# A transformer block with deformable convolution on one core: the Gelu last in its slot, the second MLP product a slot later, local convolution in 11 of 21 slots

## The chip, the cores and the metric

The kernel runs on one core of a Trainium2 chip. The time is that of the device for one execution, in microseconds. A core has five engines with a queue each: TensorE (PE, matrix products, with PEld for its weight loads), VectorE (DVE), ScalarE (ACT), GpSimd (POOL) and SyncE (SP, which issues the transfers here). Each works through its queue strictly in order and waits for the others at semaphores.

## The reference, cut to what matters

Sixteen images of 128 channels and 56x56 pixels pass through two layers, all in 32-bit floats.

```python
# layer 0
x = x + dwconv3x3(x, pos_w, pos_b)
y = ln(x, ln1_g, ln1_b)
qkv = y @ qkv_w + qkv_b                      # q, k, v of 128 channels each
# 49 windows of 8x8 pixels; each attends to the 4 windows whose mean keys fit best (topk), 4 heads
o = attention(q_window, k_of_4_windows, v_of_4_windows)
o = (o + dwconv5x5(v, lepe_w, lepe_b)) @ wo_w + wo_b
x = x + o
z = ln(x, ln2_g, ln2_b)
x = x + gelu(z @ mlp_w1 + mlp_b1) @ mlp_w2 + mlp_b2     # hidden width 384
# layer 1
gate = sigmoid(relu(w_atten @ mean(x)))
offset_feat = relu(w_off @ [relu(w_fsm @ (x + x * gate)), 2 * feat_up])
dy, dx, mask = conv3x3(offset_feat, w_offmask)          # 72 sampling points per pixel
out = relu(deformable_conv3x3(feat_up, dy, dx, mask, w_dcn) + b_dcn) + x
```

## The kernel before, in words

The work of an image is cut in two halves. Layer 0 and the offset features are the first (`xi` in the code), the deformable part is the second (`di`). While the first half of image i runs, the second half of image i-1 runs beside it on the same engines. There are 17 bodies, the first without a second half and the last without a first half, so 15 have both.

A body has 28 tiles of two pixel rows (112 pixels), and each tile has Q = 9 slots (q = 0 to 8). That makes 252 slots. A slot is a stretch of code that each engine passes in its own queue; there is no barrier between slots, only semaphores. In every slot TensorE builds sampled windows (`windows`, L1045, 32 passes), VectorE weighs them with the row weights (`weigh`, L1613), and ScalarE turns the distances of the sampling columns into hats (L1262 and L1266), three slots ahead of their use. By q a tile adds: turning the samples (L1020, `copy_samples` L1309), the 3x3 product (`deform`, L1059) in q = 5 and 6, the offset convolution (L1003) in q = 7, 8 and 0, and turning the columns (L1009) in q = 2. The windows of a slot wait until the weighing two slots before is done, since there are two banks.

The first half is hung into these slots by number. The attention of one of the 49 windows takes three slots: scores (L920), maxima (L1536), exponentials (L1211), turn of the probabilities (L929), their copy (L1218), the product with v (PV, L944), scaling of the heads (L1541, L1543). Behind the attention, each of the 7 bands of 8 pixel rows has BSL = 21 slots of its own, from slot P0 on. `post_step` gives the band b and the step k in it. Steps 0 to 9 are the output product, the second layer norm and the MLP: k = 0 adds the local convolution, 1 the output product, 2 and 3 the norm, 4 to 6 the three parts of the first MLP product with their copies to `hid` on ScalarE (L1233), 7 the Gelu over all of `hid` (L1236, with a table load ahead and another behind, L1237), 8 the second MLP product (L974) on TensorE and the residual (L1576) on VectorE, 9 the store of the band by SyncE (L580). All of them, and the local convolution too, use one bank, `bank_post`.

The local convolution (`lepe`, 25 taps, L1554 and L1557) of the next band runs on VectorE in the LSL slots ahead of that band's k = 0. `lepe_taps` spreads the 25 taps over them. Behind the last band the residual is followed by the sum over the image for the gate (`pooled`, L1581, at slot G0) and the gate itself.

Within a slot ScalarE's order is set in `body`: column distances, exponentials, offset work, then `x_slot` with the step of the band, then the copy of the samples, a mask step and the column hats. TensorE's order is: windows and sample turns, PV, scores, offset convolution, column turn, 3x3 product, then the step of the band, then the turn of the probabilities.

## Time and profile before

| what | value |
|---|---|
| three runs | 12480.57, 12480.58, 12499.51 us |
| median | 12480.58 us |
| the profiled execution | 12499.66 us |
| its span | 12497.8 us |
| mean granted TensorE clock | 0.932 |
| chain of work that ended last | PE 43%, DVE 13%, issue 12%, DVEq 9%, ACT 8%, SPq 5%, POOLq 4% |
| DMA | 1394.44 MB, mean 112 GB/s |

All durations below come from the one profiled execution. It took 19 us more than the median, and as long as the slowest of the three runs. The span is counted from its first instruction; the rest of its time lies around it. In the list of waits a row reads: who waited, for whom, microseconds in total, how many times, the longest. In a timeline a row starts with the start and the duration in microseconds; what stands in square brackets is how long the engine had been idle ahead of it and who ended that. Rows of the same kind that follow on each other are merged into one with a count. In a table of stretches the clock is in parts of TensorE's full speed.

### The profile page before, as it was taken

How to read it: one execution, taken by the hardware profiler on the slowest of the kernel's cores; microseconds unless marked ns; L12 is line 12 of the kernel's file. 1: busy time of each engine (PE TensorE's matmuls, PEld its weight loads, DVE VectorE, ACT ScalarE, POOL GpSimd, SP SyncE). 2: the span in 40 equal slices, each digit the busy share in tenths (PEclk: the TensorE clock that was granted, in tenths of full speed). 3: DMA queues.
4: the chain of work that ended last, by engine and by line, in shares of the span. 5: the costliest groups of instructions: out<-in, count | busy, mean ns of one | idle time of the engine just before them, and what ended most of it. 6: DMA issues, size and time to landing. Idle time of an engine off the chain costs nothing.

```text
span 12497.8 us, 500766 instructions
## 1 busy us (share of the span) xinstructions
PE 10355.3 (83%) x187900; PEld 7789.2 (62%) x187900; DVE 7809.1 (62%) x11604; ACT 8591.7 (69%) x19604; POOL 6689.4 (54%) x6048
## 2 busy tenths in 40 slices
PE   3678888888888888888888888888888888882888
PEld 2346666666666666666666666666666666661667
DVE  6456667566666756666675665666576566751754
ACT  1347777777777777777777777777777777771777
POOL 0025555646555564655556465555656556566578
PEclk8779999999999999999999999999999999996999
DMA  4234444444444444444444444444444444441444
GB/s 136 57 77 117 116 116 117 113 117 114 116 118 116 115 112 118 113 114 116 114 113 118 117 114 115 115 116 111 117 117 113 117 116 114 114 115 40 112 122 117
DMA packets 1841852, 1394.44 MB, mean 112 GB/s; under 512 B 1036640, under 2 KB 1828960, under 8 KB 1836960
## 3 DMA queue, kind: packets, MB, share of 16 engines
q1 hardware_dynamic: 1834468, 1356.64, 42.6%
q8 instruction: 1549, 25.38, 0.9%
q14 instruction: 1227, 10.05, 0.3%
q0 software_dynamic: 4608, 2.37, 0.1%
HBM read 1182.07 MB, written 176.18 MB: 109 GB/s over the span
## 4 chain that ended last, share of the span: by engine, by line
PE 43%; DVE 13%; issue 12%; DVEq 9%; ACT 8%; SPq 5%; POOLq 4%; POOL 3%; DMA 2%; ACTq 1%
PE windows L1045 9%; PE bank_small L1003 6%; DVE bank_post L1557 6%; DVEq L1556 5%; PE bank_small L1059 5%; PE windows L1020 4%; DVE prod L1613 3%; PE bank_post L974 3%; PE bank_scores L920 2%; DVEq L1542 2%; POOLq L701 2%; ACT hats L1262 2%; PE bank_post L970 2%; PE bank_scores L929 1%; SPq L540 1%
## 5 line engine op out<-in xcount | busy, mean ns | idle before, releaser
L1613 DVE TENSOR_TENSOR prod<-windows,wy 128x640 f32<-128x640 f32 x4032 | 3289.4, 819 | 2718.5 <-PE windows L1020 2006.7
L700 POOL TENSOR_TENSOR prod<-prod 128x768 f32<-128x768 f32 x1344 | 2453.9, 1826 | 3956.6 <-DVE prod L1613 3954.8
L1045 PEld LDWEIGHTS windows<-fx,hats 64*56 64x56 f32 x129024 | 2574.8, 131 | 1406.5 <-issue 1310.7
L1045 PE MATMUL windows<-fx,hats 64*56 64x80 f32 x129024 | 3255.3, 240 | 191.0 <-issue 61.8
L1262 ACT ACTIVATE hats<-hats,cst 128x448 f32<-128x448 f32 x4032 | 2659.5, 660 | 345.4 <-DMA hats<-sample_columns 293.4
L1266 ACT ACTIVATE hats<-hats 128x448 f32<-128x448 f32 x4032 | 2293.6, 569 | 0.8
L1557 DVE SCALAR_TENSOR_TENSOR bank_post<-xpad,lepw,bank_post 128x448 f32<-128x448 f32 x2688 | 1850.1, 688 | 221.8 <-issue 0.4
L1003 PE MATMUL bank_small<-wom,ofp 128*128 128x216 f32 x8064 | 1757.3, 355 | 79.7 <-ACT rt L1316 77.2
L702 POOL TENSOR_TENSOR prod<-prod 128x384 f32<-128x384 f32 x1344 | 1495.7, 1113 | 192.9 <-issue 1.9
L705 POOL TENSOR_TENSOR val<-prod 128x384 f32<-128x384 f32 x1344 | 1437.7, 1070 | 268.6 <-issue 224.1
L1003 PEld LDWEIGHTS bank_small<-wom,ofp 128*128 128x128 f32 x8064 | 1437.1, 194 | 140.7 <-issue 101.9
L1309 ACT ACTIVATE valt<-windows 128x224 f32<-128x224 f32 (+1 forms) x2240 | 753.9, 337 | 1089.7 <-DVE prod L1613 1037.0
L1020 PE MATMUL windows<-cst,val 128*128 128x128 f32 x4032 | 960.4, 312 | 249.6 <-POOLq L793 243.3
L1059 PE MATMUL bank_small<-valt,wdcn 128*128 128x112 f32 x8064 | 1110.8, 285 | 8.6 <-issue 7.0
L1059 PEld LDWEIGHTS bank_small<-valt,wdcn 128*128 128x128 f32 x8064 | 1046.8, 201 | 54.5 <-issue 15.0
L920 PE MATMUL bank_scores<-ksel,qbd 128*128 128x256 f32 x3136 | 890.9, 409 | 188.7 <-DVE ob L1543 88.9
L1211 ACT ACTIVATE pr<-bank_scores,nmx 128x256 f32<-128x256 f32 x1568 | 655.4, 470 | 438.2 <-DVE nmx L1536 436.7
L1507 DVE SCALAR_TENSOR_TENSOR xw<-xpad,posw,xw 128x896 f32<-128x896 f32 (+1 forms) x395 | 729.1, 1846 | 36.4 <-issue 0.5
L920 PEld LDWEIGHTS bank_scores<-ksel,qbd 128*128 128x128 f32 x3136 | 567.6, 201 | 290.3 <-issue 218.7
L1020 PEld LDWEIGHTS windows<-cst,val 128*128 128x128 f32 x4032 | 435.6, 144 | 478.4 <-POOLq L793 240.6
L929 PE MATMUL bank_scores<-cst,pr 128*128 128x128 f32 x3136 | 522.6, 292 | 248.8 <-ACT pr L1211 248.8
L681 POOL TENSOR_SCALAR pxy<-pxy 128x72 f32<-128x72 f32 x448 | 180.4, 403 | 1013.7 <-DVE pxy L1598 865.4
(197 smaller groups left out, 12188.5 us busy)
## 6 DMA issues: line engine op xcount, KB each, us to landing
hats<-sample_columns SPq DMA_DIRECT2D x2688, 294.0 KB
ksel<-k_windows SPq DMA_DIRECT2D x3136, 32.0 KB
vsel<-v_windows SPq DMA_DIRECT2D x3136, 32.0 KB
fx<-map_columns SPq DMA_DIRECT2D x64, 420.0 KB
xpad<-in_x SPq DMA_DIRECT2D x17, 1568.0 KB, 11.1
q_windows<-qb SPq DMA_DIRECT2D x112, 224.0 KB, 2.8
k_windows<-kb SPq DMA_DIRECT2D x112, 224.0 KB, 3.3
v_windows<-vb SPq DMA_DIRECT2D x112, 224.0 KB, 3.2
```

The costliest lines, as they stand in the source:

```text
L700: pool.tensor_tensor(v[:, :, 0:n], v[:, :, 0:n], v[:, :, n:2 * n], ALU.add)
L702: pool.tensor_tensor(v[:, :, 0], v[:, :, 0], v[:, :, 1], ALU.add)
L705: pool.tensor_tensor(val[t % 2][:, g * GS * CG:(g + 1) * GS * CG].rearrange("p (s c) -> p s c", c=CG), v[:, :, 0], v[:, :, 2 if n == 3 els ...
L920: mm = pe.matmul(bank_of(w)[:, h * 256:(h + 1) * 256], qbd[:, j, 2 * h:2 * h + 2, :].rearrange("p h q -> p (h q)"), ksel[s][:], start=True ...
L1003: mm = pe.matmul(bm[:, 0:3 * S], ofp[:, at:at + TP], wom[:, k, :], start=(k == 0), stop=(k == KK - 1))
L1020: mm = pe.transpose(bank[:, k % 2, SPARE:SPARE + 128], val[t % 2][:, k * 128:(k + 1) * 128], ident)
L1045: last[h] = pe.matmul(o[XP * part:XP * part + W], hat[:, W * part:W * (part + 1)], fx[XP * h:XP * h + XP, g, row:row + WR, :].rearrange("p ...
L1059: mm = pe.matmul(bm[:, 216:216 + PX], wdcn[:, k, :], valt[t % 2][:, k, :], start=(k == 0), stop=(k == KK - 1))
L1262: act.activation(chunk(n, c), chunk(n, c), ACT.Abs, bias=const("xneg")).then_inc(s_cab, 1)
L1266: act.activation(chunk(n, c), chunk(n, c), ACT.Relu, scale=-1.0, bias=1.0).then_inc(s_hat, 1)
L1557: dve.scalar_tensor_tensor(out=olv, in0=v, scalar=lepw[:, k:k + 1], in1=olv, op0=ALU.mult, op1=ALU.add)
L1613: dve.tensor_tensor(o, x, w.unsqueeze(3).to_broadcast([128, 2, CP * WR, CG]), ALU.mult).then_inc(s_wm, 1)
```

## The change

Four things change together. `gelu` becomes a function of its own, and ScalarE calls it at the end of slot k = 7, behind the copy of the samples, the mask step and the column hats. The second MLP product and the residual move from k = 8 to k = 9. SyncE's store of the band moves from k = 9 to k = 10, and the gate's first slot G0 by one. The local convolution gets LSL = 11 slots instead of 12, so it begins at k = 10. The tile of 112 pixels stays as it is.

```diff
-G0 = P0 + 6 * BSL + 8
+G0 = P0 + 6 * BSL + 9
...
-LSL = BSL - 9
+LSL = BSL - 10
...
         def post_step(n):
             m = n - P0
-            if 0 <= m < NB * BSL and m % BSL <= 9:
+            if 0 <= m < NB * BSL and m % BSL <= 10:
...
                 b, k = post_step(n)
-                if k == 9:
+                if k == 10:
                     sp.wait_ge(s_xm, cnt(i, NB, b + 1))
...
-                elif k == 8:
+                elif k == 9:
                     pe.wait_ge(s_gl, cnt(i, NB, b + 1))
...
-                elif k == 7:
-                    act.drain()
-                    act.activation(hid[:], hid[:], ACT.Gelu).then_inc(s_gl, 1)
-                    act.preload_act_table_set(exp_set)
+
+            def gelu(i):
+                act.drain()
+                act.activation(hid[:], hid[:], ACT.Gelu).then_inc(s_gl, 1)
+                act.preload_act_table_set(exp_set)
...
                         if hi is not None:
                             column_hats(hi, hg, q % CPG)
+                        if xi is not None and post_step(t * Q + q)[1] == 7:
+                            gelu(xi)
...
-                elif k == 8:
+                elif k == 9:
                     dve.wait_ge(s_po, cnt(i, 8 * NB, 8 * b + 8))
```

Three places show how the queues change, all in the loop's body in band 1, where k = 7 is q = 3. First TensorE, from the windows of slot k = 8 on; L974 is the second MLP product. Before:

```order
L1045 MATMUL windows<-fx,hats 56x80 x16
L974 MATMUL bank_post<-hid,w 128x448 x3
L926 REGISTER_ALU
L929 MATMUL bank_scores<-cst,pr 128x128 x4
L1033 REGISTER_ALU
L1045 MATMUL windows<-fx,hats 56x80 x16
L1020 MATMUL windows<-cst,val 128x128 x2
L920 MATMUL bank_scores<-ksel,qbd 128x256 x2
L1059 MATMUL bank_small<-valt,wdcn 128x112 x5
```

And now:

```order
L1045 MATMUL windows<-fx,hats 56x80 x16
L926 REGISTER_ALU
L929 MATMUL bank_scores<-cst,pr 128x128 x4
L1033 REGISTER_ALU
L1045 MATMUL windows<-fx,hats 56x80 x16
L1020 MATMUL windows<-cst,val 128x128 x2
L920 MATMUL bank_scores<-ksel,qbd 128x256 x2
L1059 MATMUL bank_small<-valt,wdcn 128x112 x5
L974 MATMUL bank_post<-hid,w 128x448 x3
```

The product stood ahead of the turn of the probabilities (L929) and now stands behind the next slot's windows, sample turns, scores and first half of the 3x3 product.

Next ScalarE in slot k = 7, from the exponentials on. Before:

```order
L1211 ACTIVATE pr<-bank_scores,nmx 128x256 x2
L1286 ACTIVATE pxy<-pxy 128x72
L1236 ACT_TABLE_LOAD
L1236 ACTIVATE hid<-hid 128x1344
L1237 ACT_TABLE_LOAD
L1288 REGISTER_ALU
L1289 ACTIVATE pxy<-pxy 128x72
L1265 REGISTER_ALU
L1266 ACTIVATE hats<-hats 128x448
L1262 ACTIVATE hats<-hats,cst 128x448
```

And now (lines behind the change count one more, L1289 is L1290):

```order
L1211 ACTIVATE pr<-bank_scores,nmx 128x256 x2
L1287 ACTIVATE pxy<-pxy 128x72
L1289 REGISTER_ALU
L1290 ACTIVATE pxy<-pxy 128x72
L1266 REGISTER_ALU
L1267 ACTIVATE hats<-hats 128x448
L1237 ACT_TABLE_LOAD
L1237 ACTIVATE hid<-hid 128x1344
L1238 ACT_TABLE_LOAD
L1263 ACTIVATE hats<-hats,cst 128x448
```

A mask step and the column hats are now ahead of the first table load; the next slot still begins behind the second.

Last VectorE, from the weighing of slot k = 8 on; L1576 (now L1579) is the residual. Before:

```order
L1613 TENSOR_TENSOR prod<-windows,wy 128x640
L1602 TENSOR_SCALAR flag<-bank_small 1x1
L1575 REGISTER_ALU
L1576 SCALAR_TENSOR_TENSOR xw<-bank_post,cols,xw 128x448
L1658 REGISTER_ALU
L1609 REGISTER_ALU
L1613 TENSOR_TENSOR prod<-windows,wy 128x640
L1554 TENSOR_SCALAR bank_post<-xpad,lepw,cols 128x448
L1557 SCALAR_TENSOR_TENSOR bank_post<-xpad,lepw,bank_post 128x448
L1535 REGISTER_ALU
L1536 TENSOR_REDUCE nmx<-bank_scores 128x2
```

And now:

```order
L1616 TENSOR_TENSOR prod<-windows,wy 128x640
L1605 TENSOR_SCALAR flag<-bank_small 1x1
L1661 REGISTER_ALU
L1612 REGISTER_ALU
L1616 TENSOR_TENSOR prod<-windows,wy 128x640
L1578 REGISTER_ALU
L1579 SCALAR_TENSOR_TENSOR xw<-bank_post,cols,xw 128x448
L1538 REGISTER_ALU
L1539 TENSOR_REDUCE nmx<-bank_scores 128x2
```

The residual is behind the weighing of slot k = 9, and that slot has no taps of the convolution any more. With 11 slots, the slots k = 10 to 20 have 2, 2, 2, 3, 2, 2, 2, 3, 2, 2 and 3 taps; with 12, the slots k = 9 to 19 had 2 each and k = 20 had 3.

## Rows read from the trace of the kernel before

**Rows 1.** the page's first part: busy time and share of each engine
```profile
PE 10355.3 (83%) x187900; PEld 7789.2 (62%) x187900; DVE 7809.1 (62%) x11604; ACT 8591.7 (69%) x19604; POOL 6689.4 (54%) x6048
```

**Rows 2.** the waits of the whole span: total us, times, longest
```profile
DVE xw L1576 <- PE bank_post L974: 561.7, 112, 15.6
...
PE bank_post L974 <- ACT hid L1236: 249.5, 112, 3.7
```

**Rows 3.** groups by line: count, busy us, mean ns, idle before
```profile
L974 PE MATMUL bank_post<-hid,w 128*128 128x448 f32 x672 | 388.3, 729 | 249.5 <-ACT hid L1236 249.5
...
L1236 ACT ACTIVATE hid<-hid 128x1344 f32<-128x1344 f32 x112 | 148.1, 1323 | 1.3
```

**Rows 4.** timeline, band 0 of one image (kind A): start, us
```profile
5473.85 2.52 PE L974 MATMUL bank_post<-hid,w 128*128 128x448 f32 x6 [1.91 <-ACT hid L1236]
...
5476.21 0.60 PE L929 MATMUL bank_scores<-cst,pr 128*128 128x128 f32 x4
...
5478.78 0.26 ACT L1271 ACTIVATE pxs<-bank_small 72x112 f32<-72x112 f32 x1 [0.64 <-PE bank_small L1009]
...
5480.55 0.81 DVE L1613 TENSOR_TENSOR prod<-windows,wy 128x640 f32<-128x640 f32 x1
...
5480.60 0.43 PE L944 MATMUL bank_scores<-pt,vsel 128*32 128x64 f32 x16 [1.21 <-ACT pt L1218]
```

**Rows 5.** timeline, band 1 of the same image (kind B)
```profile
5532.54 0.83 ACT L1211 ACTIVATE pr<-bank_scores,nmx 128x256 f32<-128x256 f32 x2
...
5533.59 1.28 ACT L1236 ACT_TABLE_LOAD   x1
...
5536.26 4.85 PE L974 MATMUL bank_post<-hid,w 128*128 128x448 f32 x6 [3.65 <-ACT hid L1236]
...
5537.52 0.26 ACT L1289 ACTIVATE pxy<-pxy 128x72 f32<-128x72 f32 x1
5537.69 0.56 ACT L1266 ACTIVATE hats<-hats 128x448 f32<-128x448 f32 x1
...
5538.15 0.65 ACT L1262 ACTIVATE hats<-hats,cst 128x448 f32<-128x448 f32 x1
...
5541.15 0.68 DVE L1576 SCALAR_TENSOR_TENSOR xw<-bank_post,cols,xw 128x448 f32<-128x448 f32 x1 [7.49 <-PE bank_post L974]
...
5541.69 0.78 PE L1045 MATMUL windows<-fx,hats 64*56 64x80 f32 x32
...
5544.41 0.38 SPq L580 DMA_DIRECT2D x_after_mlp<-xw  x1
...
5544.74 0.78 PE L1045 MATMUL windows<-fx,hats 64*56 64x80 f32 x32
...
5545.31 0.68 DVE L1536 TENSOR_REDUCE nmx<-bank_scores 128x2 f32<-128x512 f32 x1
...
5546.10 0.82 DVE L1613 TENSOR_TENSOR prod<-windows,wy 128x640 f32<-128x640 f32 x1
```

**Rows 6.** timeline, band 2 of the same image (kind C)
```profile
5601.95 2.52 PE L974 MATMUL bank_post<-hid,w 128*128 128x448 f32 x6 [0.95 <-ACT hid L1236]
...
5607.88 0.78 PE L1045 MATMUL windows<-fx,hats 64*56 64x80 f32 x32
...
5609.20 0.82 DVE L1613 TENSOR_TENSOR prod<-windows,wy 128x640 f32<-128x640 f32 x1
```

**Rows 7.** timeline, band 6 of the same image
```profile
5855.35 4.22 PE L974 MATMUL bank_post<-hid,w 128*128 128x448 f32 x6 [1.97 <-ACT hid L1236]
...
5860.38 3.42 DVE L1581 TENSOR_REDUCE pool<-xw 128x1 f32<-128x3136 f32 x1
```

**Rows 8.** busy us of each engine, granted clock, in two stretches
```profile
5483.59:5511.60 28.01, 23.79 (x509) 19.59 (x505) 26.05 (x45) 19.28 (x47) 13.85 (x13) 1.00 0.44 114
5536.26:5541.10 4.84, 4.84 (x7) 2.28 (x8) 0.00 (x0) 3.71 (x7) 0.00 (x0) 0.50 0.42 119
```

**Rows 9.** timeline of VectorE, slot 20 of band 0
```profile
5509.47 2.21 DVE L1557 SCALAR_TENSOR_TENSOR bank_post<-xpad,lepw,bank_post 128x448 f32<-128x448 f32 x3
```

## The prediction

> **What bounds the kernel now.** I read the page first. TensorE is busy 83% of the span and no other engine over 69% [rows 1], so no engine is saturated as a whole and the order inside a slot decides. An image takes 252 slots, so the changed places must be read slot by slot. The list of waits names the place: in all 112 bands TensorE's second MLP product (L974) waits for the Gelu, 249.5 us in sum, and VectorE's residual waits for that product, 561.7 us [rows 2]. The groups by line give the prices: a Gelu of 1323 ns, with a table load of 1.28 us on each side [rows 5], and six passes of the product at a mean of 729 ns [rows 3]. That mean hides two prices, as the timelines show. I call slot k the k-th slot of a band's 21. Bands differ by where k=7 falls in the 9-slot tile of the deformable part, and there are four kinds: bands 0 and 3 (A) [rows 4], 1 and 4 (B) [rows 5], 2 and 5 (C) [rows 6], and band 6, which has no attention and no convolution behind it [rows 7].
>
> In B the timeline shows windows done, then a gap of 3.65 us in front of the product, which then takes 4.85 us [rows 5]. The granted clock over it is 0.50, the lower of the two levels (1.2 GHz) [rows 8]. In A the gap is 1.91 us and the product takes 2.52 us [rows 4]; in C 0.95 us and again 2.52 us [rows 6]. Band 6 has a gap of 1.97 us and 4.22 us of product [rows 7]. So what is lost to the Gelu is: A 1.9, B 3.65+2.33, C 0.95, band 6 1.97+1.7 us.
>
> The second thing to see is behind it. In the slots k=10 to 20 VectorE is the bound: in 28.01 us it is busy 26.05 us with 45 instructions [rows 8], which leaves 0.04 us at each instruction and no wait. TensorE is busy 23.8 of these 28 us, so it has little room but some.
>
> **The change, part by part.** *Gelu last in slot 7.* No instruction is added. ScalarE's order in the slot turns: the sample copy, the mask step and the column hats go ahead of the table load. In B these are L1289 (0.26) and L1266 (0.56), which overlap: from L1289's start to the next slot's first instruction, L1262, it is 5538.15-5537.52=0.63 us [rows 5]. A and C move the same hats and a sample copy, and I take 0.6 for them too. So the Gelu ends 0.6 us later and slot 8 of ScalarE begins when it did. Nothing is lost on ScalarE, and what it did late in the slot (the sample copy, which frees TensorE's next windows) comes 3.9 us earlier.
>
> *Product one slot later.* It is now behind slot 8's turn of the probabilities, slot 9's windows, and in slot 9 whatever else the tile wants there.
>
> B: the probabilities are ready at 5532.54+0.83=5533.4 [rows 5], the turn takes 0.6 [rows 4], so windows of slot 9 start at 5534.0 and not at 5541.69. From these windows to the next ones the trace has 5544.74-5541.69=3.05 us [rows 5] (windows, sample turns, scores, first half of the 3x3 product), so the product is reached at 5537.05. The Gelu ends at 5533.59+0.63+1.28+1.32+0.05, about 5536.9: no wait. With a gap-free TensorE I take the price of A, 2.52 us, of which 2.4 pass before the next windows: 5539.4. VectorE does the residual (0.68) and the maxima (0.68) [rows 5] and weighs slot 10 at about 5541.0, where it did at 5546.10 [rows 5]: 5.1 us earlier.
>
> A: ScalarE is the limit there. Its chain from the Gelu on is unbroken but for 0.64 us in which it waited for TensorE's column turn [rows 4]; this turn now runs ahead of the product, so the 0.64 us go. The PV product needs the copied probabilities and moves from 5480.60 to about 5479.95. The product starts at about 5474.6 (Gelu 0.6 later than 5473.85, and TensorE with its windows, scores and column turn done by then) and ends at 5477.1; VectorE weighs slot 10 at 5478.5 instead of 5480.55, but in slot 11 it must scale the heads from that PV and weighs it at 5481.6 instead of 5483.59 [rows 4, 8]: 2.0 us earlier.
>
> C: TensorE is full but for the 0.95 us, and gets to the product a slot after 5601.95, when the Gelu is long done. Windows of slot 10 come 0.95 us earlier than 5607.88; VectorE's residual is now directly ahead of the maxima, which costs 0.3 of it, and it weighs slot 10 0.6 us earlier than 5609.20 [rows 6].
>
> Band 6: slots 8 and 9 now both give their windows before the wait, and the product starts at about 5856.0, 0.6 us later than 5855.35. VectorE weighs slot 9 in the wait (0.82 us saved) and only then does the residual and the 3.42 us sum for the gate [rows 7]. If the product runs at the full clock it ends at 5858.5, 1.1 us earlier; the gate then holds TensorE until about 5863 instead of 5864, with slot 10's windows done already. I take 2.0 us, between 0.6 (product still at 4.22 us) and 3.3 (full clock and the catch-up behind the gate too).
>
> *Local convolution in 11 slots.* 25 taps as before, but slot 9 has none and slots 10 to 20 have 25 instead of 23. Three taps take 2.21 us [rows 9], 0.74 each, so the two more cost 1.5 us. Before the change slot 9's two taps lay in the shadow of TensorE; with it every tap lies in slots that VectorE bounds [rows 8]. So each of the six bands followed by a convolution pays 1.5 us. Image start: band 0's own convolution starts a slot later too, in front of P0. One of its two new three-tap slots stands next to a slot in which VectorE waits for windows anyway, so I take 0.6 us, bounded by 0 and 1.5.
>
> *The rest.* SyncE's store of the band moves with the residual. In B SyncE reaches it at 5544.41 [rows 5], after the new residual, so it waits for nothing; the loads of hats behind it are wanted six slots later. POOL's row sums get their inputs earlier and are at 54% [rows 1]. The gate's steps all move by one slot and stay in order. Bodies without both halves (the first and the last) I put at 0, with 3 us either way.
>
> The sum for an image: A 2x(2.0-1.5)=1.0; B 5.1-1.5=3.6 and 3.4 for the second, which I put a little under, 7.0; C 2x(0.6-1.5)=-1.8; band 6 2.0; start -0.6; together 7.6 us. There are 15 bodies with both halves: 114 us. The profiled execution took 12499.7 us (span 12497.8) and would take 12386; it stands 19 us above the median of the runs, 12480.6, so the median goes to 12367.
>
> Bounds. A from 0 (PV no earlier) to 1.2; B from 1.3 (the low clock stays) to 4.4; C from -1.5 to -0.3; band 6 from 0.6 to 3.3; start from -1.5 to 0. All low: 2.6-3.0+0.6-1.5, that is 1.3 us lost, 20 us in all; all high: 13.9 us, 209 us. They will not all fall on one side.
>
> The Trainium skill, "TensorE: Matmul & The Clock Gate", section "HAM oscillation — how this bites in real kernels", says that a wait repeated in each round of a loop puts the array back to half rate each time, so that the work behind each wait starts cold. In B the trace agrees (0.50 over the product behind the 3.65 us gap), in A it does not (2.52 us behind 1.91 us). [...]
>
> **The rivals.** *The low clock stays in B (and band 6).* The product in slot 9 is still behind a hole, since TensorE waits from 5532.6 (where its gap begins, 3.65 us ahead of 5536.26) to 5533.4 for the probabilities in slot 8 [rows 5]. For it: band 6 has the low clock after a gap as short as A's. Against it: the 5 us of dense work now between. Price: 4.85-2.52=2.33 us in each B, and 1.4 in band 6: 7.6-6.1=1.5 us, 23 us in all, 12458.
>
> *The convolution costs nothing.* VectorE would have to wait in the slots 10 to 20 after all, for TensorE. Then 6x1.5+0.6 come back: 17.2 us an image, 258 us, 12223. Against it stands the row with 26.05 busy of 28.01 us.
>
> *Slower: the convolution decides.* If the product still waits in slot 9, because ScalarE reaches the Gelu's end later than TensorE's slot 9 by as much as now, the residual comes no earlier, and 6x1.5+0.6=9.6 us an image are paid: 144 us, 12625. It decides from the point at which slot 10 (11 in A) is weighed less than 1.3 us earlier in the mean of the six bands ((9.6-2.0)/6, with band 6's gain); I have 2.5. For it: in C that is already so. Against it: the Gelu moves by only 0.6 us and the product by a slot of 3 us.
>
> *The waits move on.* ScalarE or SyncE gets the work of B in a shorter time and gives half of it back some slots later: 7.6-3.6=4.0 us, 60 us, 12421. In B ScalarE copies the probabilities at about 5540.5, just when PV wants them.
>
> **Numbers.** Forecast 0.60; waits move on 0.15; clock stays 0.07; convolution free 0.06; slower 0.05; the rest 0.07 for what I did not see, equally spread. A difference under 0.2% (25 us) can't be told from none. Faster: 0.60+0.15+0.06 and most of the rest and a part of the clock case, 0.87; within 0.2% 0.08; slower 0.05. The range of 8 in 10 takes in the waits that move on and leaves the two far cases: 12310 to 12432.
>
> **What would show it.** In the trace after: the product's wait for the Gelu at zero in A, B and C and under 2 us in band 6; its mean near 0.45 us; the lower clock gone at B's product; slot 10's weighing 5.1 us earlier in B; VectorE still without waits in slots 10 to 20, and these slots 1.5 us longer. Wrong it would be if the product's rows stayed at 4.85 us, if C got faster, or if waits for SyncE's loads appeared behind B.

## The result and the profile after

The changed kernel takes 12382.05 us in the median of 4 runs (12376.14 to 12386.44), and the kernel before took 12481.36 us beside it (4 runs, 12480.57 to 12499.51). The ratio is 0.9917, with a 95% interval of 0.9899 to 0.9934: 99 us faster. The two profiled spans are 12497.8 and 12374.3 us, 123.5 us apart. Measured again in a later series (`changed_again`), the changed kernel took 12369.0 us, so differences from it across series are good to some 15 us.

The first line below is the page's busy time, then come the waits (engine, tile and line <- what it waited for: us in total, times, longest) and two groups by line (count, busy us, mean ns | idle before).

```profile
PE 10314.9 (83%) x187900; PEld 7790.5 (63%) x187900; DVE 7811.7 (63%) x11604; ACT 8581.8 (69%) x19604; POOL 6688.8 (54%) x6048
...
DVE xw L1579 <- PE bank_post L974: 391.9, 112, 15.2
...
L974 PE MATMUL bank_post<-hid,w 128*128 128x448 f32 x672 | 281.3, 555 | 40.7 <-ACT hid L1237 38.9
L1237 ACT ACTIVATE hid<-hid 128x1344 f32<-128x1344 f32 x112 | 148.3, 1324 | 1.3
```

No engine's busy time moves much [rows 1], as befits a change of order. What moved is the wait. The product lost 249.5 us to the Gelu and now 38.9, of which 29 are band 6's and the rest the first body's; its mean went from 729 to 555 ns [rows 3], and the residual waits 391.9 us for it where it waited 561.7 [rows 2]. These are sums over bands, and part of them was never on the path. One thing more stands in these rows: the product's line fell by 107.0 us, TensorE as a whole by only 40.4, and the mean granted clock is 0.933 where it was 0.932. So TensorE's other work became 66.6 us slower in sum: the product gained its clock, and other work lost some.

The timeline of the same image shows the places (start, us, engine, line, operation, count, [idle before <- releaser]): band 0 (A), band 1 (B), band 2 (C) and band 6.

```profile
5417.66 1.28 ACT L1238 ACT_TABLE_LOAD   x1
5417.69 2.52 PE L974 MATMUL bank_post<-hid,w 128*128 128x448 f32 x6
...
5421.45 0.81 DVE L1616 TENSOR_TENSOR prod<-windows,wy 128x640 f32<-128x640 f32 x1
5423.08 0.63 PE L944 MATMUL bank_scores<-pt,vsel 128*32 128x64 f32 x16 [2.15 <-ACT pt L1218]
...
5477.94 1.28 ACT L1237 ACT_TABLE_LOAD   x1
...
5479.23 1.32 ACT L1237 ACTIVATE hid<-hid 128x1344 f32<-128x1344 f32 x1
...
5480.58 1.28 ACT L1238 ACT_TABLE_LOAD   x1
...
5480.61 2.52 PE L974 MATMUL bank_post<-hid,w 128*128 128x448 f32 x6
5483.17 0.68 DVE L1579 SCALAR_TENSOR_TENSOR xw<-bank_post,cols,xw 128x448 f32<-128x448 f32 x1 [3.47 <-PE bank_post L974]
...
5541.52 1.33 ACT L1237 ACTIVATE hid<-hid 128x1344 f32<-128x1344 f32 x1
...
5544.54 2.42 PE L974 MATMUL bank_post<-hid,w 128*128 128x448 f32 x6
...
5546.89 0.78 PE L1045 MATMUL windows<-fx,hats 64*56 64x80 f32 x32
...
5548.21 0.82 DVE L1616 TENSOR_TENSOR prod<-windows,wy 128x640 f32<-128x640 f32 x1
...
5796.58 2.52 PE L974 MATMUL bank_post<-hid,w 128*128 128x448 f32 x6 [1.90 <-ACT hid L1237]
5799.14 0.69 DVE L1579 SCALAR_TENSOR_TENSOR xw<-bank_post,cols,xw 128x448 f32<-128x448 f32 x1 [3.78 <-PE bank_post L974]
5799.93 3.42 DVE L1584 TENSOR_REDUCE pool<-xw 128x1 f32<-128x3136 f32 x1
```

In B the product starts at 5480.61, right behind the Gelu's end (5479.23 + 1.32 = 5480.55), with no hole before it, and takes 2.52 us where it took 4.85 behind 3.65 [rows 5]. In C the Gelu is over 1.7 us before TensorE gets there (5542.85 against 5544.54). Band 6 keeps its gap (1.90 us, was 1.97), but its product takes 2.52 us and not 4.22 [rows 7]. In A TensorE waits later instead: the PV product now stands behind 2.15 us of waiting for its copied probabilities, where it was 1.21 [rows 4].

The windows confirm the clock (us, then the busy time of PE, PEld, DVE, ACT and POOL with instructions, the granted clock, the DMA share, GB/s): the product of B, then the ten slots k=11 to 20 of band 0, which answer to the first row of [rows 8].

```profile
5480.61:5483.10 2.49, 2.49 (x12) 1.09 (x10) 0.00 (x0) 2.48 (x5) 2.15 (x3) 1.00 0.79 225
5425.49:5455.18 29.69, 25.36 (x541) 20.80 (x541) 27.51 (x46) 19.97 (x48) 13.82 (x13) 0.98 0.42 109
```

The clock over B's product is 1.00, before it was 0.50. It is so in all 15 bodies with both halves: before the change the product of B took 4.18 us or more in each of the 30 cases, and after it 2.52 us in each. The ten slots of the convolution take 29.69 us instead of 28.01, with VectorE busy 27.51 and not 26.05: two more taps, 1.46 us, as the table of taps has it, and 0.2 us more.

One figure per stretch is worked out from the starts of the weighings (L1613 before, L1616 after), which every slot has: the mean over the 13 images from the second to the fourteenth, in us. The columns are slots of a band.

| stretch | before | after | moved |
|---|---|---|---|
| slots 0 to 82, ahead of band 0's k=0 | 230.97 | 229.73 | -1.24 |
| A, bands 0 / 3: k=7 to 10 | 14.33 / 14.47 | 12.10 / 12.18 | -2.23 / -2.28 |
| A: k=11 to 20 | 27.99 / 27.99 | 29.74 / 30.22 | +1.74 / +2.22 |
| B, bands 1 / 4: k=7 to 10 | 18.09 / 17.87 | 13.11 / 13.11 | -4.98 / -4.75 |
| B: k=11 to 20 | 28.08 / 28.08 | 29.73 / 29.74 | +1.65 / +1.66 |
| C, bands 2 / 5: k=7 to 10 | 15.16 / 15.16 | 14.00 / 14.00 | -1.15 / -1.16 |
| C: k=11 to 20 | 27.94 / 27.34 | 29.55 / 28.86 | +1.62 / +1.53 |
| k=0 to 6 of bands 1, 3, 4 | 60.29 | 63.04 | +2.74 |
| k=0 to 6 of bands 0, 2, 5, 6 | 81.66 | 81.08 | -0.58 |
| band 6: k=7 to 10, and the 5 slots behind | 26.02 | 24.44 | -1.57 |
| the rest | 61.74 | 61.00 | -0.75 |

The sum is -7.53 us an image; the 252nd interval, from a body's last weighing to the next body's first, is 9.65 and 9.66. The first body takes 816.3 us up to the first weighing, where it took 834.7: 18.5 us less. Fourteen bodies with both halves give 105.7 us; the fifteenth, which in both kernels holds a single wait of 242 us behind GpSimd's queue, came out 0.5 us longer; the rest 0.2 the other way. That is 18.5 + 105.7 - 0.5 - 0.2 = 123.5 us, the whole difference of the spans. The median of the runs moved by 99 only. The slots 0 to 58, which no edit touches, vary between 147.9 and 151.2 us among the profiles of this study, so one profiled execution is good to some 20 us (1 to 2 us an image), and the profile before stood 19 us above its median.

### The profile page after: what moved, and what is told of

Same layout as the page of the kernel before. It is cut to its first block, busy times and chain, and to the rows that moved or that the text cites. A ratio compares the mean times of both kernels' runs of the same rounds, so it can differ in the third digit from the quotient of the medians.

```text
span 12374.3 us, 500766 instructions
## 1 busy us (share of the span) xinstructions
PE 10314.9 (83%) x187900; PEld 7790.5 (63%) x187900; DVE 7811.7 (63%) x11604; ACT 8581.8 (69%) x19604; POOL 6688.8 (54%) x6048
## 4 chain that ended last, share of the span: by engine, by line
PE 47%; DVE 12%; issue 10%; ACT 9%; DVEq 8%; SPq 5%; POOLq 3%; POOL 2%; DMA 2%; ACTq 1%
PE windows L1045 11%; PE bank_small L1003 7%; DVE bank_post L1560 6%; PE bank_small L1059 5%; DVEq L1559 5%; PE windows L1020 4%; PE bank_scores L920 3%; DVE prod L1616 3%; ACT hats L1263 2%; DVEq L1545 2%; PE bank_scores L929 2%; SPq L540 2%; PE bank_post L970 2%; PE bank_post L974 2%; SPq L538 2%
## 5 line engine op out<-in xcount | busy, mean ns | idle before, releaser
L1616 DVE TENSOR_TENSOR prod<-windows,wy 128x640 f32<-128x640 f32 x4032 | 3288.1, 820 | 2760.0 <-PE windows L1020 2042.8
L920 PE MATMUL bank_scores<-ksel,qbd 128*128 128x256 f32 x3136 | 920.6, 420 | 221.9 <-DVE ob L1546 129.9
L929 PE MATMUL bank_scores<-cst,pr 128*128 128x128 f32 x3136 | 527.8, 294 | 296.6 <-ACT pr L1211 296.6
## 6 DMA issues: line engine op xcount, KB each, us to landing
xpad<-in_x SPq DMA_DIRECT2D x17, 1568.0 KB, 11.2
```

What stands on the lines that cost most here:

```text
L920: mm = pe.matmul(bank_of(w)[:, h * 256:(h + 1) * 256], qbd[:, j, 2 * h:2 * h + 2, :].rearrange("p h q -> p (h q)"), ksel[s][:], start=True ...
L1616: dve.tensor_tensor(o, x, w.unsqueeze(3).to_broadcast([128, 2, CP * WR, CG]), ALU.mult).then_inc(s_wm, 1)
```

## The experiments

### Each half of the change alone

`conv11_only`, on the kernel before:

```diff
-LSL = BSL - 9
+LSL = BSL - 10
```

> The kernel before with one edit: the local convolution in 11 slots, beginning at slot k=10, Gelu, product and residual where they were. Theory of the prediction (every tap in slots 10 to 20 is in a slot that VectorE bounds, slot 9's two taps were hidden): 1.5 us for each band with a convolution behind it, 9 us an image, about 135 us slower (12616). Rival, from the traces since: in slot 9 of kind A VectorE was itself late, so slot 10 comes earlier by nearly what is added and A pays about 0, C pays 1.2, B 1.5, and the image's start gains 1.2: 4.2 us an image, about 65 us slower (12546). Both expect two more three-tap slots of 0.76 us each in every band.

Measured 12622.19 us against 12480.35 (ratio 1.0114, 1.0095 to 1.0133). The sum is the theory's, and the place is partly the rival's. The convolution's ten slots grow by 1.5 to 2.2 us in every band, but in A k=7 to 10 gets 1.38 and 1.12 us shorter, and k=0 to 6 of bands 1 and 4 then 1.07 and 0.78 us longer. In B k=7 to 10 moves by -0.16 and -0.11, in C by +0.06 in both bands. So the two taps of slot 9 did lie in the shadow of TensorE in B and C, but not wholly in A, and something behind the convolution costs as much again. A part of A's gain is the clock: its product took over 3 us in 7 of 30 cases before and in 3 of 30 here.

`gelu_last_only` has ScalarE's part of the change alone, on the kernel before:

```diff
-                elif k == 7:
-                    act.drain()
...
+                        if xi is not None and post_step(t * Q + q)[1] == 7:
+                            gelu(xi)
```

> The kernel before with one edit: the Gelu last in slot k=7; product and residual stay in slot 8, the convolution has 12 slots. Theory (the gain comes from the product's place, not from the Gelu's): the Gelu ends 0.6 us later and TensorE waits for it that much longer in each of the 7 bands, 4.4 us an image, and the longer gap brings the low clock into kind A too: 65 to 120 us slower (12545 to 12600). Rival (the sample copy and the hats ahead of the Gelu bring the gain by themselves): faster, towards 12430.

Measured 12578.63 us (1.0083, 1.0066 to 1.01): 98 us slower, within what the theory gave. Its product in band 1 (B):

```profile
5557.36 1.32 ACT L1237 ACTIVATE hid<-hid 128x1344 f32<-128x1344 f32 x1
5558.74 4.09 PE L974 MATMUL bank_post<-hid,w 128*128 128x448 f32 x6 [4.41 <-ACT hid L1237]
```

The gap grows from 3.65 to 4.41 us, by the 0.6 us that the Gelu starts later and a bit more. Over k=7 to 10 it is +0.86 and +0.44 in A, +0.60 and +0.73 in B, +0.71 and +0.74 in C. One part of the theory missed: the longer gap did not bring the low clock to A. Behind 2.53 us A's product was slow (over 3 us) in 8 of 30 cases, behind 1.91 us it had been in 7.

`product_late_only` is the changed kernel with the Gelu back at its old place in the slot; the product, the residual and the 11 slots stay:

```diff
+                elif k == 7:
+                    gelu(i)
...
-                        if xi is not None and post_step(t * Q + q)[1] == 7:
-                            gelu(xi)
```

> The changed kernel with one edit undone: the Gelu back in its old place in the middle of slot k=7. Theory (both edits are needed where slot 7 has a sample copy): TensorE's windows of slot 9 need the sample copy of slot 7, which is behind the Gelu again and 3.9 us later; A loses about 2.9 us a band, C about 2, B and the last band next to nothing: 10 us an image, about 12530. Rival (only the product's place matters): within 20 us of the changed kernel, 12382.

Measured 12626.77 us (1.0114, 1.0097 to 1.0131): slower than before by as much as the convolution alone, and nearly 100 us over the 12530 that the theory gave. Against the kernel before, k=7 to 10 gives -5.11 and -4.89 in B, but +1.70 and +1.57 in A, +1.93 and +2.19 in C and +1.66 in band 6. The timeline has the reason, here slot 9's windows in band 0 (A), in band 2 (C) and in band 6, with the product behind them:

```profile
5506.16 1.28 ACT L1240 ACT_TABLE_LOAD   x1
5507.40 0.77 SPq L625 DMA_DIRECT2D hats<-sample_columns  x2
5507.46 0.26 ACT L1312 ACTIVATE valt<-windows 128x112 f32<-128x112 f32 x1
...
5507.96 0.78 PE L1045 MATMUL windows<-fx,hats 64*56 64x80 f32 x32 [3.08 <-ACT valt L1312]
...
5637.08 0.78 PE L1045 MATMUL windows<-fx,hats 64*56 64x80 f32 x32 [2.37 <-ACT valt L1312]
...
5899.37 1.33 PE L1045 MATMUL windows<-fx,hats 64*56 64x80 f32 x32 [3.72 <-ACT valt L1312]
...
5900.85 4.45 PE L974 MATMUL bank_post<-hid,w 128*128 128x448 f32 x6
```

The copy of the samples (L1312) stands behind the Gelu and both table loads, and the next windows cannot be written until it is done. While the product waited for the Gelu itself this cost nothing, since TensorE stood anyway. With the product a slot later the copy is what TensorE waits for, 3.08 us. With the Gelu last in its slot the copy is ahead of it. So neither half is worth anything alone: the Gelu's move costs 98 us, and the product's move beside 11 slots of convolution leaves the time where these 11 slots had put it (12626.77 against 12622.19). Together they gain. Against the changed kernel this one loses 3.9 us in each A, 3.1 and 3.4 in C, 3.9 in band 6, and nothing in B, where slot 7 has no such copy. The theory had 2.9, 2 and next to nothing for A, C and band 6. It left out that the windows' wait for the copy can cost the clock of the work behind it: band 6's product then took 3.79 us or more in all 15 bodies, A's over 3 us in 13 of 30 cases, where the changed kernel has 2.52 us in each.

### Is B's gain a clock or a wait?

`fill_the_gap` leaves the kernel before as it is and gives TensorE something to do while it waits: three products of the first MLP matrix in bands 1 and 4, two in band 6, whose result is overwritten by the product that follows.

```diff
+                    if b in (1, 4, 6):
+                        pe.wait_ge(s_hc, cnt(i, 2 * HID * NB, 2 * (HID * b + 3)))
+                        for _ in range(2 if b == 6 else 3):
+                            pe.matmul(bp[:, 0:BAND], w1[:, 0:C], yw[:], start=True, stop=True)
```

> The kernel before with one addition: while TensorE waits for the Gelu in bands 1, 4 (three) and 6 (two), it does idle products of the same shape as the second MLP product's into the same bank, whose result is overwritten; all work of the kernel is kept. Theory (the low clock behind the gap is a loss of its own, 2.33 us in B and 1.7 in the last band): the product runs at the full clock, 6.4 us an image, about 95 us faster (12385), as much as the whole change. Rival (the clock over the product is not what the next slots wait for, or does not follow the gap): no change, 12480.

Measured 12416.69 us (0.9954, 0.9937 to 0.997), 64 us faster than before with more work and the same dependencies. The theory had 95. The product in band 1:

```profile
5486.38 1.32 ACT L1240 ACTIVATE hid<-hid 128x1344 f32<-128x1344 f32 x1
5487.76 2.52 PE L978 MATMUL bank_post<-hid,w 128*128 128x448 f32 x6 [1.10 <-ACT hid L1240]
```

It takes 2.52 us and not 4.85, and k=7 to 10 of the two B bands gets 2.32 and 2.10 us shorter, against the 2.33 of the price in [rows 4, 5]. Band 6 gets 1.16 us and not 1.7, because its product had been slow in 10 of 15 bodies only. The slots k=0 to 6 of bands 1 to 5 then give 1.35 us an image back. That leaves 4.2 us an image, 63 us in 15 bodies. So of B's 5.0 us in the change, 2.2 are clock and 2.8 the wait. B's product is slow behind some 3.65 us of waiting in each image, and has the full clock once the hole is filled. The Trainium skill, "TensorE: Matmul & The Clock Gate", section "HAM oscillation — how this bites in real kernels", tells of a loop in which TensorE waits about 3 to 5 us for a DMA in every round and starts each round at half rate. B, with a wait of that size, agrees. Band 6 and A wait under 2 us, less than the loop told of there, so they neither bear it out nor speak against it, as the prediction has it for A. After the change band 6's product has the full clock behind 1.90 us of waiting.

### The convolution back in 12 slots

The table of stretches says that the 11 slots cost 1.5 to 2.2 us a band. Nothing forces them: the residual reads `bank_post` in slot 9, and the convolution's first two taps may stand behind it in the same slot. `conv12_behind` is the changed kernel with

```diff
-LSL = BSL - 10
+LSL = BSL - 9
```

> The changed kernel with one edit: the convolution in 12 slots again, so that two taps stand in slot k=9 behind the residual. Theory (in the convolution's stretch VectorE bounds, and what counts is the number of taps behind the residual, 25 in both): within 15 us of the changed kernel (12367 to 12397). Rival (the three-tap slots make TensorE idle, lower its clock and so delay the next band's slots k=1 and 2, +0.6 to +1.2 us in bands 1, 3 and 4 of the trace after): without two of the three such slots these 2.7 us an image come back and it is about 40 us faster (12342); against it, slot 10's maxima now stand behind two taps.

Measured 12341.96 us (0.9893, 0.9877 to 0.991), 40 us under the changed kernel's median, as the rival had it and not the theory. But its profile did not say where: k=7 to 10 grows by 1.05 to 1.5 us, the ten slots behind shrink by 1.5 to 2.2, and over slots 59 to 251 this leaves 0.3 us an image. So both were measured again, side by side.

> The changed kernel as it is, beside the next one on the same chip, so that the 40 us between it and conv12_behind are measured in one comparison: 12370 to 12390.

> conv12_behind as it was. If its lead of 40 us came from the convolution's slots, it stays at 30 us or more before the changed kernel (12350 or less). If it lay in the runs (its trace gains 0.3 us an image in slots 59 to 251 and the rest in slots that the edit doesn't touch), the two stand within 15 us of each other.

The two give 12369.0 us (0.9902, 0.9885 to 0.9919) and 12337.69 us (0.9878, 0.986 to 0.9896). The lead is 31 us; their intervals overlap a little, and the medians agree with the first pair. In these profiles the lead is 3.5 us an image over slots 59 to 251, and it has two places. In B and C the two taps move from one stretch to the other nearly at no gain (k=7 to 10 +1.5 us, k=11 to 20 -1.5 to -1.7), but in A they win 1.1 us in each band, because the ten slots there fall from 30.2 and 30.1 to 28.0. And slot k=1 behind them takes 2.71 instead of 3.32 us in band 1, 2.15 instead of 2.71 in band 3, 2.68 instead of 3.24 in band 4, while k=0 to 6 of bands 2, 5 and 6 get 1.26 us longer, against 2.27 us shorter in bands 1, 3 and 4. That is the item of 2.74 us in the table above that no term of the prediction had.

### What makes slot 1 behind a convolution longer

The windows and the timeline of the changed kernel in the sixth image, band 2's k=20 to band 3's k=2, where the convolution's last slot has three taps:

```profile
4851.00:4854.00 3.00, 1.92 (x37) 1.40 (x37) 2.69 (x6) 2.61 (x8) 0.53 (x2) 1.00 0.88 189
4854.00:4857.00 3.00, 1.48 (x36) 0.86 (x36) 2.91 (x5) 2.04 (x5) 1.60 (x1) 0.92 0.96 232
4857.00:4860.00 3.00, 2.56 (x34) 1.53 (x34) 1.83 (x5) 1.94 (x6) 2.65 (x4) 0.50 0.73 158
```

```profile
4852.37 2.22 DVE L1560 SCALAR_TENSOR_TENSOR bank_post<-xpad,lepw,bank_post 128x448 f32<-128x448 f32 x3
...
4854.82 0.43 PE L944 MATMUL bank_scores<-pt,vsel 128*32 128x64 f32 x16 [1.20 <-ACT pt L1218]
...
4859.79 1.86 PE L960 MATMUL bank_post<-xw,cst 128*128 128x448 f32 x2
4859.90 0.82 DVE L1616 TENSOR_TENSOR prod<-windows,wy 128x640 f32<-128x640 f32 x1 [0.76 <-PE windows L1045]
```

TensorE is busy 1.92 and 1.48 of 3 us while VectorE makes the last three taps. Then the clock drops to 0.50, and VectorE waits for the windows, 0.76 us. Behind bands 0 and 3 the low clock comes a little earlier, over slot k=20: 0.69 and 0.62 in the mean of 13 images. In one of them it stayed at 1.00 behind band 0, and there slot 1 took 2.27 us; in the twelve others, with 0.59 to 0.74, it took 3.07 to 3.39. The theory was that filling TensorE there buys back the clock. `fill_the_end` makes the windows twice in k=19, 20 and the next k=0:

```diff
-                for j in range(CP):
+                for j in [j for _ in range(rounds) for j in range(CP)]:
...
-                            windows(di, t, q)
+                            windows(di, t, q, 2 if xi is not None and ends_taps(n) else 1)
```

> The changed kernel; in the last slots of each convolution stretch (k=19, 20 and the next band's k=0) TensorE does its window passes twice, with the same result, in time in which it waits for VectorE. Theory (TensorE idles there behind the slower VectorE, its clock is lowered and the next band's slots k=1 and 2 pay 0.6 to 1.2 us in bands 1, 3 and 4): the granted clock stays full there, slots k=1 and 2 are as in the kernel before, 2.7 us an image, 40 us faster (12342). Rival (TensorE is late there by its own work): each doubled round costs its 0.78 us where it counts, no gain or up to 5 us an image slower (12382 to 12460).

Measured 12448.54 us (0.9974, 0.9962 to 0.9986; 10 runs): 80 us slower than the changed kernel. The theory was right at its own place and wrong in the sum. The clock in slot k=20 behind bands 0 and 3 rises to 1.00 and 0.93, that in slot 1 behind band 2 from 0.55 to 0.88. Slot 1 of bands 1 and 4 falls from 3.13 to 2.60 and from 3.27 to 2.63 us; k=0 to 6 of bands 1, 3 and 4 gets 0.53, 0.41 and 0.64 us back. But in bands 2 and 5, where slot 1 was at 3.28 with the full clock, it rises to 3.96 and 4.02, and k=0 to 6 costs 1.31 and 1.66 us. There a lower clock has come over slot k=17, ahead of the doubled windows: 0.70 and 0.63, where it was 0.96. Three places without doubled windows cost too: slots 71 to 82 1.78, band 6's k=7 to 10 0.68, slots 229 to 250 0.85. The net is 4.2 us an image lost, with 1.6 gained where the theory looked; the interval at the loop's turn adds 1.2 (10.82 against 9.66). Against the second profile of the changed kernel the net is 2.4 us, with 1.6 more at the turn. So idle work that pays in a real hole did not pay here. That it costs because TensorE has no room is my reading; the costs away from the doubled windows are not explained by it.

### Two taps on GpSimd

GpSimd is at 54% of the span [rows 1], and the convolution is bound by VectorE. `pool_taps2` gives two of the 25 taps to GpSimd, which makes them ahead of time in a buffer of its own, `le`; VectorE's first tap adds it instead of the bias. The 23 others stay in 11 slots.

```diff
+                if j == 0:
...
+                    last = pool.tensor_scalar(o, v, lepw[:, k:k + 1], col(LB), ALU.mult, ALU.add)
+                else:
...
+                    pool.tensor_scalar(u, v, lepw[:, k:k + 1], None, ALU.mult)
+                    pool.drain()
+                    last = pool.tensor_tensor(o, o, u, ALU.add)
...
-                    dve.tensor_scalar(olv, v, lepw[:, 0:1], col(LB), ALU.mult, ALU.add)
+                    dve.wait_ge(s_le, cnt(i, NB, b + 1))
+                    dve.scalar_tensor_tensor(out=olv, in0=v, scalar=lepw[:, 0:1],
+                                             in1=le[:].rearrange("p (r c) -> p r c", c=W),
+                                             op0=ALU.mult, op1=ALU.add).then_inc(s_lr, 1)
```

> The changed kernel, with two of the 25 taps of the convolution done by GpSimd ahead of VectorE's (in a buffer of their own, while the band before is in its MLP); VectorE's first tap takes up their sum. The slots 10 to 20 then have 23 taps and one three-tap slot, as in the kernel before. Theory (VectorE bounds there, a tap costs 0.76 us): 1.5 us for each of 7 bands, 10 us an image, and the delays in slots k=1 and 2 gone, 2 us more: about 170 us faster than the changed kernel (12210). Rival (TensorE has fallen in behind VectorE and becomes the bound, or GpSimd's longer work delays the samples): half of it or less, 12300 or more.

> The same with four taps on GpSimd: VectorE has 21 in the slots 10 to 20, one in the first and two in each other. Theory: 3.0 us for each of 7 bands, 21 us an image, 315 us faster than the changed kernel (12067), if VectorE still bounds. Rival (TensorE, busy 24 of 28 us there, becomes the bound after the first two taps): the second two taps bring less than 40% of the first two, about 12150.

Two taps give 12218.21 us (0.979, 0.9774 to 0.9807), the fastest kernel of the study, 164 us under the changed one (151 under its second measurement). Four taps give 12222.49 (0.9803, 0.9786 to 0.9819), no more than two, where the theory had another 143 us and the rival 60. Band 0's k=11 to 20, first with two taps moved, then with four:

```profile
5359.74:5387.76 28.02, 24.80 (x503) 20.58 (x504) 26.07 (x45) 20.76 (x51) 13.82 (x13) 0.95 0.46 115
```

```profile
5358.38:5386.67 28.29, 25.66 (x498) 21.24 (x499) 25.65 (x42) 20.63 (x50) 14.57 (x14) 0.86 0.44 114
```

With two taps gone these slots are back at 28.02 us in this image, 1.67 less than 29.69; in the mean of 13 images it is 28.42 against 29.74. With four, VectorE is busy 0.42 us less and the stretch is 0.27 us longer in this image, while TensorE's busy time rises from 24.80 to 25.66 as its clock falls from 0.95 to 0.86; in the mean the stretch is 0.48 us shorter, a third of the 1.5 us of two taps. So down to 23 taps VectorE mostly bounds the convolution, and past that it does so only in part. Over an image the four taps gain 2.9 us more than two in the six ten-slot stretches and 2.1 more at k=7 to 10, and give 5.9 back in k=0 to 6, where bands 1, 2 and 5 are 1.29, 1.66 and 2.99 us longer than in the changed kernel. VectorE's later taps are as fast as before, with a median of 689 ns; only its first, which reads GpSimd's sum, sometimes waits for GpSimd, as told at the end.

The 164 us do not come from the taps alone. That the expected time (12210) was met is in part luck: the theory had 12 us an image from the slots. The spans differ by 153 us: 10.8 in the first body, 127.2 in fourteen bodies, 16.3 in the fifteenth. Of the 9.2 us of a body, 4.6 come in its slots and 4.6 at the loop's turn, where the interval between weighings falls from 9.66 to 5.08 us. The first weighing of a body, in the changed kernel and then with two taps moved:

```profile
5887.53 0.82 DVE L1616 TENSOR_TENSOR prod<-windows,wy 128x640 f32<-128x640 f32 x1 [9.11 <-issue]
```

```profile
5809.54 0.82 DVE L1667 TENSOR_TENSOR prod<-windows,wy 128x640 f32<-128x640 f32 x1 [3.85 <-PE windows L1068]
```

VectorE waited 9.11 us for nothing that the profile shows, and now 3.85 for TensorE's windows. Not all of the 4.6 us stays: by the weighing of the new body's slot 4 it is 3.3 us (16.76 against 13.42 behind the last weighing), where TensorE waits for its own instructions a second time, and slots 0 to 58 as a whole are 1.05 us longer. Either the shorter program of VectorE does this (two operations fewer in each band), or what GpSimd's new instructions change. `taps23` is the changed kernel without two of the taps, on any engine:

```diff
-            return b, range(25 * j // LSL, 25 * (j + 1) // LSL)
+            return b, range(23 * j // LSL, 23 * (j + 1) // LSL)
```

> The changed kernel with two of the 25 taps of the convolution left out on every engine (the last two; they are missing in the output), so VectorE has exactly two operations fewer in each band and GpSimd has none more. It separates two sources of the gain of the kernel with two taps on GpSimd (12218, 164 us under the changed one). There the slots inside the bodies gave 4.6 us an image, and the loop's turn, from the last weighing of a body to the first of the next, another 4.6 (from 9.7 to 5.1 us, a wait of VectorE for its own instructions that was gone). Theory: the turn depends on the length of VectorE's program alone, so it falls to about 5 us here too and the time is within 25 us of 12218, perhaps a little lower since GpSimd is free of the taps. Rival: the turn became short by what GpSimd's instructions do to the order or the spacing of the programs; then it stays at 9 to 10 us and the time is about 12218+60=12280, between 12255 and 12310.

Measured 12268.12 us (12242.75 to 12292.18; 0.9844, 0.9829 to 0.9859). The turn takes 4.77 us in the mean of the thirteen turns (4.3 to 5.4), the theory's figure, with no new work on GpSimd: two VectorE operations fewer in each band are enough. The total lies in the rival's range all the same, 50 us above the two taps on GpSimd with less work. I cannot place this difference: the slots 71 to 250 of the two profiles differ in both directions, by 1.3 us at most in a stretch, and the profiled span, 12240.9 us, is itself 27 us under the median.

`pool_taps2_fill` adds the double windows of `fill_the_end` to it.

> pool_taps2 with the same doubled window passes. Theory: its convolution stretches are at the low clock for 4 to 6 us in kinds A and B; with full clock the slots k=1 and 2 of bands 1 to 5 come back, about 3 us an image, 45 us faster than pool_taps2 (12173). Rival: with two taps less VectorE leaves TensorE no time to give away, and the doubled passes cost 1 to 3 us an image: 12235 to 12265.

Measured 12337.2 us (0.9884, 0.9863 to 0.9905), 119 us slower than the two taps without them, and far over the rival's 12265 too. Of it 5.3 us a body are the loop's turn, back at 10.35 us, this time with TensorE late (it waits 2.73 and 2.87 us for its own instructions there). The same remedy fails twice, and a longer turn of the loop is a second price of it.

## Why the prediction was right, and where it was not

**B.** Predicted 5.1 us earlier, measured 4.98 and 4.75. The product in B waits for nothing, has the full clock, and the experiment with the filled gap measured the clock's part by itself. The Gelu's end and TensorE's arrival nearly coincide (5480.55 and 5480.61), as in the prediction's sum. Two slips in the text cost nothing: by that sum the dense work between slot 8's hole and the product is 3.65 us and not 5, and the mean of one pass is 555 ns and not near 450, since the passes overlap (six take 2.52 us).

**The convolution.** Predicted 1.5 us a band on VectorE's path; measured 1.5 to 1.7 in four bands, 1.74 and 2.22 in A. (The row with 28.01 us that the prediction reads as slots 10 to 20 covers slots 11 to 20.) Alone it made the kernel 142 us slower, against the 144 of the rival in which it decides.

**A.** Predicted 2.0, measured 2.23 and 2.28, but for a reason that I had only in part. I said that every tap of slot 9 lay in TensorE's shadow. In A that was wrong: taking them away gives 1.38 and 1.12 us at k=7 to 10 by itself, a few tenths of it by a product that was slow less often. The product and the Gelu together give the other 0.85 to 1.2. Part of the gain is a clock that I had not priced: A's product was slow in 7 of 30 cases, 0.4 to 0.5 us a band in the mean, and is so in none after the change. PV came 1.13 us earlier (10.22 us behind the weighing of slot 7, where it was 11.35 in band 0's mean), 0.65 forecast.

**C.** Predicted 0.6, measured 1.15 and 1.16. The 0.3 us that I charged for the residual directly ahead of the maxima were not paid: from the windows of slot 10 to its weighing it is 1.32 us, as before (5546.89 to 5548.21, and 5607.88 to 5609.20 in [rows 6]). That leaves the whole gap of 0.95 and 0.2 us of which I have no account. With its convolution a band of C is still 0.4 to 0.5 us slower, so this was not the sign of "C got faster".

**Band 6.** Predicted 2.0, measured 1.57 with the slots behind the gate. Its product got the full clock in all 15 bodies, which I had put between the two readings; the 1.7 us of its low clock had been lost in 10 of the 15 only.

**What followed the convolution.** The step that failed: I let a stretch end where the convolution ends. The slots k=0 to 6 of bands 1, 3 and 4 got 0.63, 1.21 and 0.90 us longer, 2.74 in all. The rival in which waits move on had 3.6 us at this size, but in B's neighbours of ScalarE and SyncE; it came with TensorE's clock, behind the three-tap slots.

**Start.** Predicted a loss of 0.6, measured a gain of 1.24 over slots 0 to 82. The convolution in 11 slots has -0.95 of it by itself in slots 71 to 82, but the Gelu's move, which leaves that place alone, has -0.77, and the changed kernel's second profile stands 0.65 us from its first there, so I do not call the cause found.

**The first body.** The other step that failed: I put bodies without both halves at 0 with 3 us either way, and the first gave 18.5 us, a fifth of what the median moved. The second profile of the changed kernel has 13.1 (821.7 us), and `product_late_only` 21.3, while the two kernels with the product in its old place and no idle work have 3.2 and 3.4. So most of it comes from the product's move. Rows of the kernel before, and then of the changed one, in its bands 0 and 1:

```profile
481.60 3.63 PE L974 MATMUL bank_post<-hid,w 128*128 128x448 f32 x6 [3.61 <-ACT hid L1236]
...
528.50 4.85 PE L974 MATMUL bank_post<-hid,w 128*128 128x448 f32 x6 [3.61 <-ACT hid L1236]
```

```profile
480.19 2.52 PE L974 MATMUL bank_post<-hid,w 128*128 128x448 f32 x6 [0.78 <-ACT hid L1237]
...
526.80 2.52 PE L974 MATMUL bank_post<-hid,w 128*128 128x448 f32 x6 [1.16 <-ACT hid L1237]
```

There is no deformable part here, so every band has a gap as in B, 3.5 to 3.6 us, and the slow product behind it. After the change the Gelu does not end sooner, but TensorE has had other work in between, waits 0.8 to 1.2 us and runs at the full clock. That is 1.1 us in the first of these and 2.3 in the second. Band 6 alone keeps its wait (3.46 us) and a slow product (4.47). Over the seven bands the product's own time falls by 12.3 us, from 31.9 to 19.6. The filled gap alone gave 15.0 us in this body (819.7 against 834.7), though its products fell by only 7.2 us, so a part of it lies beyond the product.

**The sum.** 15 x 7.6 = 114 us was 14 x 7.55 = 106 in bodies with both halves. The errors in it (C +1.1, start +1.8 and the like on one side, 2.7 behind the convolutions and A's dearer slots on the other) cancel, and the first body's 18.5 us are more than the 8 that these bodies fell short by. That the median came within 15 us of the forecast (12382 against 12367) is in part luck; the mechanism in B, the larger part of the gain, is not.

**What stays open.** Why `taps23` is not as fast as the kernel that does its two taps on GpSimd; why the same hole of TensorE lowers the clock in one image and not in the next (the ten slots of band 0 range from 29.5 to 30.3 us within one profile); what makes slots 0 to 58 vary; how much of the 31 us of 12 convolution slots is the clock behind three-tap slots and how much their place; and why the clock falls in slot k=17 ahead of the doubled windows.

## What to carry to other kernels

A wait on a critical operation hides others behind it: before you move the waiting instruction away, list what else its releaser's queue holds up, and move that too, or the gain turns into a loss as here (12627 against 12382 us for the same product a slot later). A hole in front of TensorE costs its length and can cost the clock of the work behind it (always behind 3.65 us here, sometimes behind 1.91); filling it with idle products measures the second part by itself, but only where the hole is real. And when a term is a stretch's own length, look at the stretch behind it and at the bodies of the loop that lack a part, because there nothing else covers the wait.

## What the runs showed of the hardware

The loop's turn costs 9.7 us in the mean from weighing to weighing (7.5 to 11.2 before, 8.5 to 10.7 after the change), against 2.3 to 3 us for a slot, and VectorE's wait in it is put down to nothing that the profile shows. The first of the fifteen bodies stands ahead of the loop and the last image's second half behind it, and at these two joins, where no engine jumps back, the same interval is 2.4 and 1.8 us before, 2.3 and 2.2 after the change. With fourteen VectorE operations fewer in a body the turn took 4.8 to 5.1 us; with more on TensorE 10.4 to 10.8. So it belongs to the jump, and it changed with the number of instructions; what it is made of, no run here shows.

A gap of the same length left TensorE at either clock. In the image shown, 1.91 us in A had the full clock and 1.97 us in band 6 the lower one [rows 4, 7]. Over all 15 bodies of the kernel before, the product behind 1.91 us was slow (up to 4.22 us and not 2.52) in 7 of 30 cases and behind 1.95 to 1.97 us in band 6 in 10 of 15; after the change it was slow behind 1.80 to 1.96 us in none of 15. Behind 3.47 to 3.66 us it was slow in 30 of 30.

The switch of ScalarE's table costs its 1.28 us and nothing more that this trace shows: in B the load starts at 5477.94 and the Gelu at 5479.23, and the next load starts 0.03 us after the Gelu's end. The Trainium skill, "ScalarE: Activation LUTs", section "What ACT_TABLE_LOAD costs", puts a drain of about 1380 ns beside each load; the 1283 ns of the load agree with the trace, for the drain these rows leave no room, so the measurement decides.

A tap on GpSimd takes 1.41 us for the multiplication and 1.14 for the addition of 128x448 elements, against 0.69 for VectorE's tap in one instruction; it pays where GpSimd has the time. The first one, which multiplies and adds the bias in one instruction, had a median of 0.71 us, half of the multiplication alone.

VectorE's first tap then reads two tiles of the same on-chip memory, `xpad` and `le`, and there GpSimd does hold it up. In `pool_taps2` 41 of the 112 such taps took 0.79 to 1.51 us, and each of these ended 0.49 us behind the end of a GpSimd instruction that ran beside it; the other 71 took 0.69. Here is the longest (L1606); the 2464 taps with `bank_post` as second input took 0.687 to 0.693 us throughout.

```profile
1708.47 1.51 DVE L1606 SCALAR_TENSOR_TENSOR bank_post<-xpad,lepw,le 128x448 f32<-128x448 f32 x1 [0.16 <-issue]
1708.48 1.00 POOL L723 TENSOR_TENSOR val<-prod 128x384 f32<-128x384 f32 x1 [0.20 <-issue]
```

These waits come to 12 us in the whole span of that kernel.
